# Decoder layer on eight cores: query tiles pipelined in the attention, graph biases as matmuls, folds and weight splits moved

## The diff under test

The attention's scores, maxima, exponentials and weighed values are made in six steps of 1,024 columns: two for the first query tile (four pairs each), four for the second (two pairs each). The second tile's turns, the first tile's projection and its layernorm are interleaved with them. The fillers between the score groups are gone (`WARM_SCORES`, `WARM_PROBS`). The folds of the second graph layer move into its predecessor's units, and all leaky relus of the first layer come behind the exponentials. The graph biases reach the features by a matmul of ones with a bias row, which two transfers of single words bring ahead of the expert weights. Splits of expert chunks 3 to 9 are now all inside the expert loop. Residuals of the second attention tile, of the second norm and of the last one are added by matmuls with the identity, and the last inverse deviation comes from ScalarE's square root.

```diff
...
-ACT_UNITS = (2, 5, 7, 11)
+ACT_UNITS = (1, 3, 5, 7, 11)
...
-WARM_START, WARM_LOAD, WARM_FOLD, WARM_ROPE, WARM_NORM, WARM_UNIT, WARM_SUMS = 14, 2, 3, 1, 8, 1, 2
-WARM_TURN, WARM_SPLIT, WARM_SPREAD, WARM_OWN, WARM_LAST_OWN, WARM_BACK, WARM_FFN = 3, 2, 6, 4, 1, 4, 12
+WARM_START, WARM_LOAD, WARM_FOLD, WARM_ROPE, WARM_NORM, WARM_UNIT, WARM_SUMS = 14, 2, 3, 1, 2, 1, 1
+WARM_TURN, WARM_SPLIT, WARM_SPREAD, WARM_OWN, WARM_LAST_OWN, WARM_BACK, WARM_FFN = 2, 2, 6, 4, 1, 2, 9
...
+            sp.dma_start(cm[:], cmask).then_inc(S["mask_loaded"], 16)
             sp.dma_start(wqkv_sb[:, :, QK:3 * D], wqkv[:, :, QK:3 * D]).then_inc(S["wv_loaded"], 16)
             sp.dma_start(brow, bvo.unsqueeze(0).broadcast_to([P, 2, D])).then_inc(S["bias_loaded"], 16)
-            sp.dma_start(cm[:], cmask).then_inc(S["mask_loaded"], 16)
...
             sp.dma_start(gw[:, :, G_W1F:G_W1R], gatw[:, :, G_W1F:G_W1R]).then_inc(S["gat_w_loaded"], 16)
+
+            sp.wait_ge(S["row_lo"], 2)
+            for i in range(NT):
+                sp.dma_start(rows_sb[:, i * D:(i + 1) * D].rearrange("o (k p) -> o k p", p=P),
+                             gatw[:, :, G_B + i:G_B + i + 1].rearrange("p k i -> i k p"),
+                             allow_slow_non_contiguous=True).then_inc(S["bias_rows_loaded"], 16)
...
-            sp.wait_ge(S["pv_done"], NH // 4)
+            sp.wait_ge(S["pv_done"], NT * NH // 4)
...
-            for a in range(PAIRS):
-                pool.wait_ge(S["exp_done"], a + 1)
-                blocks = pT[:, 2 * a:2 * a + 2, 0:2 * P]
-                pool.affine_select(blocks, blocks, [[0, 2], [0, 2], [1, P]], ALU.is_ge, 0.0, base=0,
+            for i in range(6):
+                pool.wait_ge(S["exp_done"], i + 1)
+                blocks = p0[:, 8 * i:8 * i + 8, :] if i < 2 else p1[:, 4 * (i - 2):4 * (i - 1), P:T]
+                pool.affine_select(blocks, blocks, [[0, 8 if i < 2 else 4], [1, P]], ALU.is_ge, 0.0, base=0,
                                    channel_multiplier=-1).then_inc(S["masked"], 1)
...
+            high_part(1, q3, 0, 2, "q3_hi")
+            turned_parts(2)
+            high_part(1, k3, D, 1, "k3_hi")
+            for n in range(3, 8):
+                turned_parts(n)
+            turned_maxima(0)
+            numerators(0)
+            numerators(1)
+            act.wait_ge(S["bias_rows_loaded"], 32)
+            act.wait_ge(S["proj_ps"], NT)
+            act.activation(row2[0:1, :], rows_sb[:], ACT.Copy).then_inc(S["bias_hi"], 1)
             act.wait_ge(S["ns_ps"], 1)
             act.activation(nshi[:], PS[0:64, 7, 0:T], ACT.Copy).then_inc(S["act_step"], 1)
-            for n in (6, 7):
-                turned_keys(n)
-            for n in range(2):
-                leaky_scores(n, first_bank[n], 0)
-            turned_maxima(0)
-            for a in range(PAIRS):
-                if a == 2:
-                    turned_maxima(1)
-                numerators(a)
-            leaky_scores(2, first_bank[2], 0)
+            turned_maxima(1)
+            numerators(2)
+            numerators(3)
+            turned_maxima(2)
+            numerators(4)
+            numerators(5)
+            leaky_scores(0, first_bank[0], 0)
+            leaky_scores(1, first_bank[1], 0)
...
-            act.wait_ge(S["ffn_w0_loaded"], 16 * 2)
-            high_weights(WHOLE, 0)
+            leaky_scores(2, first_bank[2], 0)
             leaky_scores(3, first_bank[3], 0)
-            high_weights(WHOLE, 1)
-
-            act.wait_ge(S["oT_ps"], 1)
-            act.activation(oT[:, :, 0:P], PS[:, 4, 0:D].rearrange("p (k n) -> p k n", k=KD),
-                           ACT.Copy).then_inc(S["oT_ready0"], 1)
-            act.wait_ge(S["feat_ps"], 1)
-            features(0, 0, NT, 6)
-            for w in range(2):
-                high_weights(WHOLE + 1, w)
-            for w in range(2):
-                high_weights(WHOLE + 2, w)
             for n in range(UNITS):
+                if n == 2:
...
+                        c0 = f * 2 * GH
+                        act.activation(fold1[:, f, :].rearrange("p (s c) -> p s c", s=2)[:, :, 0:GH],
+                                       PS[:, 6, c0:c0 + GH].unsqueeze(1).broadcast_to([P, 2, GH]), ACT.Copy)
+                        ins = act.activation(folds1[:, f, :], PS[:, 6, c0 + GH:c0 + 2 * GH], ACT.Copy)
+                    ins.then_inc(S["fold1_ready"], 1)
+                if n == 7:
...
             if by_act(UNITS - 1):
                 turned_weights(UNITS - 1)
-            elu_exp(0)
-            act.wait_ge(S["mask_ready"], NT)
-            act.activation(x1own[:, 0, :], x1[:, 0, :], ACT.Copy, scale=half[0]).then_inc(S["own_part"], 1)
+            spread_reciprocals_of(1)
             elu_exp(1)
+            act.wait_ge(S["ffn_w0_loaded"], 16 * 2)
+            for w in range(2):
+                high_weights(WHOLE, w)
...
-                if WHOLE <= c and c + SLOTS < NCH:
-                    act.wait_ge(S["u_ready"], c + 1)
+                if c + SLOTS < NCH:
+                    if WHOLE <= c:
+                        act.wait_ge(S["u_ready"], c + 1)
                     for w in range(2):
                         high_weights(c + SLOTS, w)
...
+            def graph_bias(layer, tiles, bank):
+
+                pe.wait_ge(S["bias_lo"], 1)
+                pe.matmul(PS[:, bank, 0:tiles * D].rearrange("p (t c) -> p t c", c=D), ones2[:],
+                          row2[:, layer * D:(layer + 1) * D].unsqueeze(1).broadcast_to([64, tiles, D]), start=True, stop=False,
+                          skip_group_check=True)
+
+            def graph_features(t, bank, src):
 
                 for k, (a, w) in enumerate(src):
-                    mm = pe.matmul(PS[:, bank, t * D:(t + 1) * D], a, w, start=(start and k == 0), stop=(k == len(src) - 1),
+                    mm = pe.matmul(PS[:, bank, t * D:(t + 1) * D], a, w, start=False, stop=(k == len(src) - 1),
                                    skip_group_check=True)
...
-            def scores(u):
-                if u == 0 or u == 4:
...
+            def mask_scores(i):
+
                 for r in range(2):
-                    at = slice(SLOT * r, SLOT * (r + 1))
-                    pe.matmul(PS[:, base + r, 0:P], q3T[at, u, 0:P], k3T[at, u, 0:P], start=True, stop=False,
+                    bank = PS[:, maxima_bank[i] + r, :]
+                    blocks = bank.rearrange("p (a q) -> p a q", q=P) if i < 2 else bank.rearrange("p (a k q) -> p a k q", k=2, q=P)[:, :, 1, :]
+                    pe.matmul(blocks, identb, maskq.unsqueeze(1).broadcast_to([P, 4 if i < 2 else 2, P]), start=True, stop=False,
                               skip_group_check=True)
-                for r in range(2):
-                    at = slice(SLOT * r, SLOT * (r + 1))
-                    pe.matmul(PS[:, base + r, P:CAUSAL], q3T[at, u, P:T], k3T[at, u, :], start=False, stop=False,
-                              skip_group_check=True)
-                for r in range(2):
-                    for c0 in (0, T):
-                        mm = pe.matmul(PS[:, base + r, c0:c0 + P], identb, maskq, start=False, stop=True, skip_group_check=True)
+
+            def scores(i):
+
+                pairs, q, keys = (range(4 * i, 4 * i + 4), slice(0, P), slice(0, P)) if i < 2 else \
+                    (range(2 * i - 4, 2 * i - 2), slice(P, T), slice(0, T))
+                cols = 512 // len(pairs)
+                for a in pairs:
+                    for r in range(2):
+                        at = slice(SLOT * r, SLOT * (r + 1))
+                        c0 = (a - pairs[0]) * cols
+                        mm = pe.matmul(PS[:, maxima_bank[i] + r, c0:c0 + cols], q3T[at, a, q], k3T[at, a, keys], start=False,
+                                       stop=True, skip_group_check=True)
                 mm.then_inc(S["s_ready"], 1)
...
-            pe.wait_ge(S["mask_loaded"], 16)
-            pe.wait_ge(S["onehot_ready"], 1)
-            for u in range(PAIRS):
-                if u == 5:
-                    turn_maxima(0)
-                scores(u)
-                if u in WARM_SCORES:
-                    keep_warm(1, 4, 384)
-                if u == 0:
-                    pe.wait_ge(S["ns_ready"], 1)
...
-            for a in range(PAIRS):
-                scoresT(a)
-                if a < WARM_PROBS:
-                    keep_warm(1, 4)
-                if a == 2:
...
 
+
+            pe.wait_ge(S["mask_loaded"], 16)
+            pe.wait_ge(S["rope_done"], 4)
+            mask_scores(0)
+            pe.wait_ge(S["qT_dve"], 1)
+            pe.wait_ge(S["qT_act"], 1)
+            scores(0)
+            pe.wait_ge(S["qlo_dve"], 1)
+            turn_parts(4)
+            pe.wait_ge(S["v_ready"], 1)
+            mask_scores(1)
+            pe.wait_ge(S["qT_dve"], 2)
+            pe.wait_ge(S["qT_act"], 2)
+            scores(1)
+            turn_parts(5)
+            pe.wait_ge(S["klo_dve"], 1)
+            turn_parts(6)
+            turn_parts(7)
```

(220 more changed lines are left out.)

442 lines of the change are left out of this document (193 added, 249 removed).

## The computation

```python
# 1: causal attention with rotary positions, 16 heads of 16
q, k, v = split(x @ w_qkv.T + b_qkv); q, k = rope(q), rope(k)
attn = softmax(where(causal, -inf, q @ k.T * 16 ** -0.5))
x = layernorm(x + (attn @ v) @ w_out.T + b_out)
# 2: two graph attention layers on ctx (256 nodes, 64 features, 8 heads of 32); x is the adjacency
feat = h @ W
e = leaky_relu(feat @ a_self [:, None] + feat @ a_neigh [None, :], 0.2) + -1e10 * (1 - x)
h = elu(softmax(e) @ feat + b)            # twice, W0 then W1
x = layernorm(x + h)
# 3: 16 experts of 176 (top 4 of 16 weigh them) and a shared expert of 704
out = sum_e comb[e] * ((silu(x @ gate_e.T) * (x @ up_e.T)) @ down_e.T) + sigmoid(..) * shared(x)
x = layernorm(x + out)
```

## The kernel as it stood

| what | before |
|---|---|
| time, median of 3 runs | 123.91 us (122.76 to 128.49) |
| the profiled execution's own time | 123.14 us |
| its span on the slowest core | 121.4 us (119.5 to 121.4 over 8 cores) |
| PE busy | 110.2 us (91%), of it L509, the fillers, 26.2 us |
| DVE / ACT / POOL busy | 79.3 / 62.0 / 16.6 us |
| granted TensorE clock, mean | 0.996 |
| chain that ended last, by engine | issue 32%, PE 27%, DVE 16%, ACT 12%, DMA 7% |

### Profiler output for the unedited kernel

The page is one execution under the profiler, slowest core; times in us unless marked ns, Lnnn a source line. Parts: engine busy times, 40 slices in busy tenths (PEclk is TensorE's granted clock), DMA queues, the critical chain, the costliest instruction groups (busy, mean ns, idle before and its releaser), DMA issues.

```text
span 121.4 us, 2080 instructions; the slowest of 8 cores (119.5 to 121.4 us)
## 1 busy us (share of the span) xinstructions
PE 110.2 (91%) x764; PEld 77.3 (64%) x764; DVE 79.3 (65%) x226; ACT 62.0 (51%) x150; POOL 16.6 (14%) x31
## 2 busy tenths in 40 slices
PE   7996998989999997789999999799999999999940
PEld 2432876755665672356667547356899999999820
DVE  2209669889121889999897877738999868433231
ACT  4232184740979992898622994126267476113000
POOL 7000990000484004000000000002000000000001
PEclk9999999999999999999999999999999999999998
DMA  2996899998992399830000000000000000000001
GB/s 29 252 236 119 268 323 327 325 351 308 355 329 85 123 331 302 305 157 0 0 5 0 0 0 0 3 0 0 5 0 0 0 0 0 0 5 0 0 0 43
DMA packets 3579, 13.92 MB, mean 115 GB/s; under 512 B 305, under 2 KB 1713, under 8 KB 3442
## 3 DMA queue, kind: packets, MB, share of 16 engines
q1 hardware_dynamic: 3282, 13.27, 34.4%
q10 hardware_dynamic: 288, 0.52, 2.1%
HBM read 13.66 MB, written 0.13 MB: 114 GB/s over the span
## 4 chain that ended last, share of the span: by engine, by line
issue 32%; PE 27%; DVE 16%; ACT 12%; DMA 7%; SPq 2%; POOL 1%; POOLq 0%; DVEq 0%; ACTq 0%
DMA wqkv_sb<-in_wqkv 7%; ACT work L372 5%; PE PS L509 5%; PE PS L728 3%; PE PS L650 3%; ACT work L363 2%; DVE negm L953 2%; DVE work L1017 2%; PE PS L627 2%; PE PS L532 2%; DVE negm L952 2%; PE PS L635 1%; PE PS L568 1%; ACT qk L378 1%; PE PS L656 1%
## 5 line engine op out<-in xcount | busy, mean ns | idle before, releaser
L509 PE MATMUL PS<-const-bfloat16-1.0 128*128 128x512 bf16 (+1 forms) x90 | 26.2, 401 | 1.5 <-PEq L1305 0.8
L859 PE MATMUL PS<-w,spare 128*128 128x352 f32 x96 | 18.1, 337 | 0.0
L859 PEld LDWEIGHTS PS<-w,spare 128*128 128x128 f32 x96 | 15.7, 189 | 0.4
L509 PEld LDWEIGHTS PS<-const-bfloat16-1.0 128*128 128x128 bf16 x90 | 8.9, 104 | 11.0 <-issue 4.7
L372 ACT ACTIVATE work<-work,gmin 128x256 f32<-128x256 f32 x24 | 12.0, 512 | 3.1 <-DVE gmin L1017 3.1
L875 PE MATMUL PS<-probs,work 128*128 128x256 f32 (+1 forms) x56 | 13.3, 381 | 0.0
L311 POOL TENSOR_TENSOR rstd<-vareps,mhalf 128x1 f32<-128x1 f32 x4 | 2.3, 580 | 74.3 <-DVE vareps L996 43.0
L363 ACT ACTIVATE work<-PS,self 128x256 f32<-128x256 f32 x24 | 9.3, 484 | 3.6 <-PE PS L581 3.5
L875 PEld LDWEIGHTS PS<-probs,work 128*128 128x128 f32 (+1 forms) x56 | 10.2, 190 | 1.4 <-issue 0.3
L1199 DVE SCALAR_TENSOR_TENSOR qk<-gy,comb,PS 128x176 f32<-128x176 f32 x20 | 7.0, 393 | 6.3 <-PE PS L859 6.2
L1017 DVE CUSTOM_DVE_ANT_0 work<-work,mk 128x256 f32<-128x256 f32 x24 | 8.9, 422 | 1.6 <-ACT work L363 1.4
(11 more groups left out here) (182 smaller groups left out, 193.1 us busy)
## 6 DMA issues: line engine op xcount, KB each, us to landing
probs<-in_wdown SPq DMA_DIRECT2D x1, 3584.0 KB, 15.3
wg_sb<-in_wgate SPq DMA_DIRECT2D x2, 1760.0 KB, 17.7
wu_sb<-in_wup SPq DMA_DIRECT2D x2, 1760.0 KB, 22.0
wqkv_sb<-in_wqkv ACTq DMA_DIRECT2D x2, 256.0 KB, 4.6
gw<-in_gatw SPq DMA_DIRECT2D x1, 371.0 KB, 6.8
xT_sb<-in_xT SPq DMA_DIRECT2D x2, 128.0 KB, 4.6
wqkv_sb<-in_wqkv SPq DMA_DIRECT2D x1, 256.0 KB, 7.9
x<-in_bvo SPq DMA_DIRECT2D x1, 256.0 KB, 9.5
```

Of the source, the lines that this page charges most:

```text
L509: pe.matmul(PS[:, bank, 0:cols], warm[:, 0:P], warm[:, 0:cols], start=True, stop=True, skip_group_check=True)
L859: mm = pe.matmul(PS[:, bank + c % 2, 0:CH], a, b, start=(n == 0), stop=(n == len(terms) - 1))
```

## Timing with the edit

Over four runs of each, the changed kernel took 115.31 us (median; 114.67 to 115.45) against 123.5 us: ratio 0.935, 95% interval 0.927 to 0.942. Its profiled execution took 115.45 us with a span of 113.7 us. It was run again in another session: 115.34 us, ratio 0.937 (0.932 to 0.942).

What follows compares the result with a forecast made beforehand. Until the expert loop a chain through VectorE and ScalarE, not TensorE's own work, was taken as the bound. Sum: 123.9 - 8.5 (ahead of the loop) - 2 (tails and norms) + 1 (expert loop) = 114.4 us, range 110.5 to 119.5.

Steps and rivals of the forecast that it cites:

- The gain ahead of the expert loop: Start to the units' last exponential: 58.5 us before, near 49 after; 9 to 10 us saved, cut to 8.5.
- First scores near 17 us: Attention: the first tile's scores start before the second tile is turned, near 17 us instead of 20.85.
- Six reductions of 1,024 columns at 1.0 us: Attention maxima on VectorE: 1.0 us each, extrapolated from 256 and 512 columns, ending near 26.5 us with splits and copies between.
- Last attention exponential near 30: Attention on ScalarE: the exponentials overlap the maxima and end near 30 us, instead of about 37.8.
- Last leaky relu near 36.5: ScalarE after the attention exponentials: four calls at 1.57 us until about 36.5, with the tiles' layernorms hidden behind them.
- Units' last exponential near 49: Graph units: eight at 0.98 us, four copies at 0.6, moved folds and features, about 12 us; 58.5 becomes near 49.
- The tails: Two elu tails and two last norms: biases in the features and residuals as matmuls save some 1 us at each pair.
- The expert loop: Expert loop: takes back about 1 us, as VectorE's some 3 us per 3.5 us chunk period fits but starts late.
- cut for handovers: Gain up to the units' last exponential: the estimated 9 to 10 us was lowered to 8.5 for handovers.
- The way to the other side: Expert loop's first third at TensorE's lower clock without fillers, bias transfers holding up ScalarE in attention: about 127 us; slower 0.04.

## Review

### Why the prediction came out right, and where its steps did not

**The main cause of the 8.2 us is the pipelining of the two query tiles**: the first tile's scores start before the second tile is turned, and the first tile is divided, projected and normalised under the second tile's exponentials. Behind it, and only with it, comes the move of the weight splits. Three runs of the changed kernel, each with one part undone and read where the clock held, show it:
- Both tiles finished together, with fillers holding the clock: 118.01 us against 115.34, so 2.7 us (the last unit exponential at 48.25 us from the first projection, not 45.60).
- The second tile's turns put ahead of the first scores: the sixteen cores that kept their clock, of nine executions, had spans of 114.65 us on average against 113.0, so 1.6 us. At the first maximum this order costs 3.0 us (13.79 and 10.77 us on the earliest cores); the rest is made up behind it.
- The weight splits put back in front of the graph units, with fillers: 118.42 us, so 3.1 us; it still beats the old kernel (123.25 us in that session) by 4.8.

Moved alone in the old kernel the same splits brought nothing (ratio 1.003, 0.999 to 1.007): there VectorE's chain of layernorms was what the units waited for (their first step at 47.47 us), and ScalarE had time for the splits. In the new order the leaky relus run straight into the unit exponentials (41.20 to 52.2 us), and ScalarE has none. The three prices were taken one at a time, and whether they add up was not shown: the run that undid the overlap of the tiles as a whole lost the clock on every core (134.77 us).

**The gain ahead of the expert loop: forecast 8.5 us up to the units' last exponential, measured 6.1** (51.60 to 45.47 us from the first projection). The forecast had the right mechanism and the right start of the scores. It had the maxima and the leaky relus too short, and the units too long:
- First scores near 17 us: 16.55, and the first maximum at 17.55. This step held, and it is 4.1 us of the gain.
- Six reductions of 1,024 columns at 1.0 us, maxima finished near 26.5: they ended at 29.7, 3.2 us late. Each took 1.22 us, which is 1.3 us of it, and VectorE waited 2.2 us for TensorE between them, for which the forecast had no term; splits and copies took 0.3 us less than it left for them. The 1.0 us is what a line through 0.40 and 0.60 us gives, and these are pieces of the chain of waits, where an instruction counts only from the end of the one before it. The durations in the trace of the kernel before are 0.42 us for 256 columns and 0.68 for 512, so 0.26 per 256 more, and 0.42 + 3 x 0.26 = 1.20:

```profile
22.05 0.68 DVE L953 TENSOR_REDUCE negm<-PS 128x2 f32<-128x512 f32 x1
```

  The Trainium skill, "VectorE: DVE Perf Modes", section "The perf-mode tier table (the rule you actually need)", gives tensor_reduce one rate for bf16 and fp32, in SBUF and in PSUM. For fp32 from PSUM the trace agrees: 0.26 us more per 256 columns up to 512, and 0.27 up to 1,024. The stretch from first maximum to last attention exponential took as long as before (16.2 and 16.1 us).
- Last attention exponential near 30: 33.8, as much late as the maxima and a little more.
- Last leaky relu near 36.5, with the finish hidden behind it: 41.1. ScalarE lost 1.38 us of that to the order of TensorE's queue, where the first tile's projection stands ahead of the second group of the graph units' scores, which the leaky relus read; with the projection moved behind them the pause was gone. It cost little, as VectorE's first minima were ready only at 41.16 us. Hidden the finish was: the first unit came at 40.40 us, 6.6 us behind the last exponential where the old kernel took 9.7.
- Units' last exponential near 49, some 12.5 us behind the last leaky relu: 52.2, and 11.1 us behind it. This term was too long and gave 1.4 us back. From their first step the units take 11.8 us instead of the old 10.9, as ScalarE is full from the leaky relus on.

**The tails (division, elu, the second graph layer and its norm) and the end: forecast 2 us, measured 2.2** (1.6 up to the router's maximum, 0.6 behind the last down matmul). Which of biases in the features, residuals as matmuls and the square root gives how much was not tried.

**The expert loop: forecast 1 us back, measured 0.5**, 35.6 to 36.1 us from the router's maximum to the last down matmul. With the splits put back early the same stretch took 35.7 us, so it is the late splits, as forecast.

The sum was right within 0.9 us (114.4 and 115.31), and that closeness is in part luck: the shortfall of 2.4 us ahead of the loop was partly met by the loop's 0.5 and the tails' 0.2; and the median of the kernel before was 0.4 lower in these runs than the one the sum began from (114.4 + 2.4 - 0.5 - 0.2 - 0.4 = 115.7; the rest is between means of cores and the median of the slowest). The 2.4 us are themselves a balance on one core's times: 3.2 us late at the last maximum, 1.4 more by the last leaky relu, 1.4 back in the units, and 1.0 that the forecast had cut for handovers.

**The way to the other side** was that TensorE's clock falls without the fillers and the single-word transfers hold up ScalarE, for 127 us. Neither happened in the changed kernel: the clock was full in all slices but the last, and ScalarE copies the bias words at 26.35 us right behind an exponential. But the first half of it is a danger that four orders without added fillers met. The old kernel with 48 fillers instead of 90 took 131.56 us against 128.02 with 90 in the same session, its clock at 0.50 behind the layernorms on all cores and at the end of the scores on four. The changed kernel with its tiles finished together, without added fillers, had the clock at 0.50 for 6.8 us on four cores and 10.2 on the other four around an idle stretch of 3.27 us, and took 125.52 us at best. The changed kernel with early splits (125.67 us) had it at 0.50 for 6.8 us on all, and with the second tile's turns first (126.63 us) for 10 to 24 us on seven cores. The fillers went from 90 to 47 without harm because the overlap leaves fewer holes: TensorE was busy for 4.00, 3.50, 3.64 and 4.00 us of the four stretches of 4 us from 14 to 30 us; the old kernel with 48 fillers had 3.17 and 3.20 in the last two, on a core whose clock held. The removal of fillers is no source of the gain: on the cores of the old kernel that kept their clock with 48 of them, the last attention exponential came 0.15 us earlier. The Trainium skill, "TensorE: Matmul & The Clock Gate", section "HAM oscillation — how this bites in real kernels", describes a kernel in which TensorE waits between pieces of work and starts the next one at the low clock. The 3.27 us of idling agree on four cores, whose clock fell within the pause; on the other four the next work ran 0.6 to 1.3 us at the full clock before it fell.

What stays open: the split of the 2.2 us of tails and end; what the regrouping into steps of 1,024 columns gives by itself, as no run with a held clock has it without the overlap; and why, of one program's cores, some keep the clock and some do not.

### What to carry to other kernels

Where a serial chain through VectorE and ScalarE sets the end, order the work so that one tile's tail runs under the next tile's exponentials, and then move every other task off the engine that this makes the bound: a move that is worth nothing in the old order can be worth 3 us in the new one. Fillers are worth the clock that they hold, and nothing was gained by taking them out: a reordering that opens a gap of 3 us on TensorE costs the gap and then the clock behind it, so read the granted clock before an experiment is priced. Read the cost of a wider operation off a line through two measured widths, not off the wider one's share.

### What the runs showed that was not expected

- Around an idle stretch of TensorE of 3.3 us the clock was at 0.50 for 6.8 us (10.2 on four cores of one run), and that alone cost 2.4 us at the units' last exponential in one order (50.67 and 48.25 us) and 2.1 in the other (51.09 and 49.02).
- No such stretch is needed: with the second tile's turns ahead of the first scores, TensorE was busy 2.6 of 4 us, then 3.8 and then 2.9 to 3.3 of 4 (part of the latter already at the lower clock), with no pause above 1.4 us, and seven cores of eight lost the clock for a while (spans 118.7 to 124.7 us), one kept it (114.9 us, clock 0.996), with the same program. In the old kernel with 48 fillers four cores lost it at the end of the scores, with no pause above 0.46 us.
- The two transfers of 256 single words for the bias rows hold the issuing queue for 6.11 us (5.5 to 6.7 on the other cores looked at; what it waits for ahead of them was ready by 5.4 us), against 0.3 to 1.1 us for its other issues, and the expert weights' first issue goes out at 13.78 us. Here nothing waited for it. The sync queue of the changed kernel (start us, duration us):

```profile
7.01 0.56 SPq L271 DMA_DIRECT2D gw<-in_gatw  x1
7.62 6.11 SPq L275 DMA_DIRECT2D rows_sb<-in_gatw  x2
13.78 1.01 SPq L279 DMA_DIRECT2D wg_sb<-in_wgate  x1
```
